# Stage boundaries of a fused four-layer graph network: barriers without the GpSimd drain, and set-up work moved into neighbouring programs

**Trace summary.** The page is one execution under the profiler, slowest core; times in us unless marked ns, Lnnn a source line. Parts: engine busy times, 40 slices in busy tenths (PEclk is TensorE's granted clock), DMA queues, the critical chain, the costliest instruction groups (busy, mean ns, idle before and its releaser), DMA issues. The chain is left out here.

```text
span 4724.6 us, 79487 instructions
## 1 busy us (share of the span) xinstructions
PE 2978.8 (63%) x16421; PEld 2270.8 (48%) x16421; DVE 3249.1 (69%) x8136; ACT 1617.1 (34%) x4109; POOL 3297.4 (70%) x3443
## 2 busy tenths in 40 slices
PE   3355555555356665555758888888856666666666
PEld 2255555555233333333457778778743334334333
DVE  8666666666355555555857777777665888888885
ACT  8311111111145554444413333333222444444442
POOL 5677777777677777774367777777544777777773
PEclk9999999999965555555579999998856898888996
DMA  2233333333366666664178888888522666666662
GB/s 57 44 80 78 78 79 78 78 78 78 88 208 211 215 216 212 211 213 141 55 261 288 282 277 276 276 280 282 181 58 85 182 183 181 184 182 184 181 185 66
DMA packets 666451, 775.94 MB, mean 164 GB/s; under 512 B 259392, under 2 KB 529587, under 8 KB 666388
## 3 DMA queue, kind: packets, MB, share of 16 engines
q1 hardware_dynamic: 404340, 454.83, 31.9%
q0 software_dynamic: 111360, 133.32, 12.5%
q10 hardware_dynamic: 150688, 187.09, 11.0%
HBM read 428.34 MB, written 346.54 MB: 164 GB/s over the span
## 5 line engine op out<-in xcount | busy, mean ns | idle before, releaser
L655 POOL DMA_INDIRECT rec_s<-r_rec,r_place_i x808 | 778.5, 964 | 256.2 <-issue 234.5
L2055 POOL DMA_INDIRECT e_bg<-b_tab,e_idx x808 | 770.0, 953 | 257.7 <-issue 219.4
L1843 POOL DMA_INDIRECT e_feats<-n_tab,e_idx x808 | 762.3, 944 | 246.3 <-issue 239.3
L1587 POOL DMA_INDIRECT e_x<-in_x,e_idx x707 | 681.1, 963 | 237.6 <-issue 214.5
L617 PE MATMUL r_got<-r_seen,r_hot_t 128*128 128x25 f32 x1616 | 379.5, 388 | 417.8 <-issue 293.0
L617 PEld LDWEIGHTS r_got<-r_seen,r_hot_t 128*128 128x128 f32 x1616 | 359.7, 328 | 433.9 <-issue 301.8
L559 DVE SCALAR_TENSOR_TENSOR r_junk<-r_row,key,consts 128x128 bf16<-128x128 int32 x808 | 237.4, 349 | 311.1 <-DMA r_row<-in_src_flat 311.1
L2095 PE MATMUL e_z<-e_h,e_w 128*128 128x512 f32 x404 | 268.7, 752 | 204.7 <-ACT e_h L2115 204.7
L1906 PE MATMUL e_qp<-e_qg,e_same 128*128 128x194 f32 x1616 | 301.6, 341 | 139.4 <-DVE e_prod L1983 96.0
L636 ACT CAST r_hot_t<-r_flip 128x512 f32<-128x512 bf16 x202 | 118.2, 585 | 784.2 <-PE r_flip L602 784.2
L1916 PE MATMUL e_sump<-e_weighted,e_same 128*128 128x194 f32 x1616 | 365.0, 383 | 2.7 <-ACT e_rows L1955 0.2
(11 more groups left out here) (372 smaller groups left out, 7051.1 us busy)
## 6 DMA issues: line engine op xcount, KB each, us to landing
run<-e_rows ACTq DMA_DIRECT2D x404, 256.0 KB
run<-e_rows ACTq DMA_DIRECT2D x101, 784.0 KB
q_rows<-e_zero SPq DMA_DIRECT2D x101, 776.0 KB
e_qg<-q_rows SPq DMA_DIRECT2D x101, 776.0 KB
r_row<-in_src_flat SPq DMA_DIRECT2D x202, 256.0 KB
a_rows<-e_zero SPq DMA_DIRECT2D x101, 512.0 KB
e_ag<-a_rows SPq DMA_DIRECT2D x202, 256.0 KB, 3.7
e_dst<-dst_keys SPq DMA_DIRECT2D x101, 256.0 KB
```

The source lines that it names most:

```text
L655: pool.indirect_dma_start(rec_s, bass.IndirectOffsetOnAxis(place_i[:, ch.s, t:t + 1], 0), rec[:, ch.s, t, :], None).then_inc(sent[ch.s], 16)
L1587: pool.indirect_dma_start(sent_x[:, un.s, q, h, :], None, a["x"], bass.IndirectOffsetOnAxis(idx[:, un.s, h, q:q + 1], 0)).then_inc(got[un. ...
L1843: pool.indirect_dma_start(feats[:, un.s, t, 0:D], None, n_tab, bass.IndirectOffsetOnAxis(idx[:, un.at(four), t:t + 1], 0)).then_inc(got[un ...
L2055: pool.indirect_dma_start(b_g[:, ch.s, t, :], None, b_tab, bass.IndirectOffsetOnAxis(idx[:, ch.s, t:t + 1], 0)).then_inc(got[ch.s], 16)
```

**Starting point.**

| what | value |
|---|---|
| time, median of 3 | 4719.95 us |
| the profiled execution's own time | 4726.4 us |
| its span | 4724.6 us |
| GpSimd (POOL) busy | 3297.4 us, 70% of the span |
| VectorE (DVE) busy | 3249.1 us, 69% |
| TensorE (PE) busy | 2978.8 us, 63% |
| ScalarE (ACT) busy | 1617.1 us, 34% |

**Computes.**

```python
x = _layernorm(x + L0(x, edge_attr_16, src, dst))   # mish(x[src] + e@We + b), summed by dst; MLP
x = _layernorm(x + L1(edge_attr_32, src))           # sum, max, mean of the edges by src; MLP
x = _layernorm(x + L2(x, edge_attr_32, src, dst))   # 2-head attention by dst; MLP
x = _layernorm(x + L3(x, src, dst, edge_weight1))   # silu MLP per edge on x[src], x[dst]; summed by src; MLP
```

**Patch.**

`starts` is no program any more: its VectorE and TensorE parts run inside the sort's program, for the sources at its head and for the destinations after the last chunk. In `load_keys` the source keys come first; the fill of `keep_f` is issued there, and what only the sort needs is waited for in the sort. The small operands of `edges01`, `edges2` and `edges3` join the list of weights that is loaded during the histogram, and the buffers that these stages cleared in programs of their own are cleared in `load_keys` or inside the stage.

```diff
         def end_stage():
-            nc.all_engine_barrier()
+            nc.all_engine_barrier(sem_only=True)
             nc.clear_and_free_semaphores(taken_sems)
             taken_sems.clear()
-            nc.all_engine_barrier()
+            nc.all_engine_barrier(sem_only=True)
...
+        weight_views += [
+            (we[0:16, 0:D], a["L0_We_kernel"]), (we[16:32, D:P], a["L0_We_kernel"]),
+            (be[0:D, :], as_column(a["L0_We_bias"])), (be[D:P, :], as_column(a["L0_We_bias"])),
+            (src_c[:, :], a["src_cols"]), (first_i[:, :], a["dst_first"]),
+            (w3d[:, :], a["L3_eW1"][2 * D:2 * D + 1, :].rearrange("a b -> (a b)").partition_broadcast(P)),
+            (w3m[:, :], a["L3_eW2"]), (w3c[:, 0:1], as_column(a["L3_eb1"])), (w3c[:, 1:2], as_column(a["L3_eb2"]))]
...
         def load_keys():
...
-            with nc.Block() as block:
+            with nc.Block(no_gpsimd_drain=True) as block:
                 @block.sync
                 def _(sp):
                     sp.dma_start(consts[:, :], a["consts"]).then_inc(loaded, 16)
                     sp.dma_start(keys_i[:, 0, :], a["src_cols"]).then_inc(loaded, 16)
-                    sp.dma_start(keys_i[:, 1, :], a["dst_cols"]).then_inc(loaded, 16)
                     sp.dma_start(src_i[:, :], a["src_rows"]).then_inc(loaded, 16)
+                    sp.wait_ge(blank, 4)
+                    sp.dma_start(keep_f.rearrange("(p f) o -> p (f o)", p=P), keep1_f[:, :]).then_inc(inited, 16)
+                    sp.dma_start(keys_i[:, 1, :], a["dst_cols"]).then_inc(rest, 16)
...
-                    dve.wait_ge(loaded, 112)
+                    dve.wait_ge(loaded, 48)
...
         def sort_by_source(inited, rest):
...
                     @block.vector
                     def _(dve):
-                        dve.memset(zero_f[:, :], 0.0)
-                        dve.memset(keep1_f[:, :], 1.0).then_inc(keep1_made, 1)
-
+                        starts_on(dve, 0, src_sums, w[:, 0], copied[0], prefixed[0], chain[0])
+                        dve.tensor_copy(key[:, :], keys_i[:, 0, :])
                         dve.tensor_copy(seen[:, RING - 1, TPC - 1], start[0][:, :]).then_inc(seeded, 1)
+                        dve.wait_ge(rest, 64)
...
+                        dve.wait_ge(final, 1)
+                        starts_on(dve, 1, dst_sums, w[:, 1], copied[1], prefixed[1], chain[1])
...
                     @block.gpsimd
                     def _(pool):
                         pool.wait_ge(inited, 16)
+                        pool.wait_ge(chain[0], MARKS_AT)
                         for b in range(BLOCKS):
                             pool.indirect_dma_start(keep_f, bass.IndirectOffsetOnAxis(mark_i[0][:, b:b + 1], 0),
                                                     zero_f[:, :], None).then_inc(marked, 16)
...
         def edges01():
...
-                with nc.Block() as block:
-                    @block.vector
-                    def _(dve):
-                        dve.memset(zero[:, :], 0.0).then_inc(zeroed, 1)
-                        dve.memset(we[:, :], 0.0).then_inc(zeroed, 1)
-                        dve.wait_ge(zeroed, 2)
-                load([(we[0:16, 0:D], a["L0_We_kernel"]), (we[16:32, D:P], a["L0_We_kernel"]),
-                      (be[0:D, :], a["L0_We_bias"].rearrange("(p o) -> p o", o=1)),
-                      (be[D:P, :], a["L0_We_bias"].rearrange("(p o) -> p o", o=1))], "e0w")
...
         def edges2():
...
-                with nc.Block() as block:
-                    @block.vector
-                    def _(dve):
-                        dve.memset(feats[:, :, :, D:D + 1], 1.0).then_inc(ready, 1)
-                        dve.memset(zero[:, :], 0.0).then_inc(ready, 1)
-                        dve.wait_ge(ready, 34)
-
-                    @block.sync
-                    def _(sp):
-                        sp.dma_start(src_c[:, :], a["src_cols"]).then_inc(ready, 16)
-                        sp.dma_start(first_i[:, :], a["dst_first"]).then_inc(ready, 16)
-                        sp.wait_ge(ready, 34)
...
+                        dve.memset(zero[:, :], 0.0).then_inc(ready, 1)
+                        dve.memset(feats[:, :, :, D:D + 1], 1.0).then_inc(ready, 1)
...
         def edges3():
...
-                load([(w_d[:, :], a["L3_eW1"][2 * D:2 * D + 1, :].rearrange("a b -> (a b)").partition_broadcast(P)),
-                      (w2[:, :], a["L3_eW2"]), (b1[:, :], b1v), (b2[:, :], b2v)], "e3w")
```

More of the change, by code:

```diff
@@ L218, in program @@
             ("e", [D, 2 * P]), ("x", [D, P]), ("a", [P, P]), ("b1", [P, 1]), ("b", [P, D]), ("b2", [P, D])))
+        src_c, first_i = sb("src_c", [P, TILES], I32), sb("first_i", [P, 7], I32)
+        w3d, w3m, w3c = sb("w3d", [P, P]), sb("w3m", [P, P]), sb("w3c", [P, 2])
+        we, be = sb("w0we", [32, P]), sb("w0be", [P, 1])
         weights_in = top.enter_context(nc.semaphore("weights_in"))
@@ L273, in program @@
         early_x = sb("early_x", [P, UNITS, D], F32, early_ctx)
+        q_zero = sb("q_zero", [P, PER * QW], F32, early_ctx)
         sort = ExitStack()
@@ L291, in program @@
         zero_f = sb("zero_f", [P, 1], F32, sort)
-        dst_sums = sort.enter_context(nc.psum_tensor("dst_sums", [P, 512], F32))[:, 0:BLOCKS]
-        iota_p = sort.enter_context(nc.psum_tensor("iota_p", [P, 512], F32))[:, 0:P]
+        sums_bank = sort.enter_context(nc.psum_tensor("key_sums", [P, 512], F32))
+        src_sums, dst_sums = sums_bank[:, 0:BLOCKS], sums_bank[:, 64:64 + BLOCKS]
+        iota_bank = sort.enter_context(nc.psum_tensor("iota_p", [P, 512], F32))
+        iota_p, totals = iota_bank[:, 0:P], iota_bank[:, P:2 * P].rearrange("p (a b) -> p a b", a=2)
         next_in = top.enter_context(nc.semaphore("next_in"))
         def load_keys():
-            loaded, split, made = sem("k_loaded"), sem("k_split"), sem("k_made")
-            with nc.Block() as block:
+            loaded, split, inited, rest = sem("k_loaded"), sem("k_split"), sem("k_inited"), sem("k_rest")
+            made, blank = sem("k_made"), sem("k_blank")
+            with nc.Block(no_gpsimd_drain=True) as block:
                 @block.sync
@@ L304, in _ @@
                     sp.dma_start(keys_i[:, 0, :], a["src_cols"]).then_inc(loaded, 16)
-                    sp.dma_start(keys_i[:, 1, :], a["dst_cols"]).then_inc(loaded, 16)
                     sp.dma_start(src_i[:, :], a["src_rows"]).then_inc(loaded, 16)
+                    sp.wait_ge(blank, 4)
+                    sp.dma_start(keep_f.rearrange("(p f) o -> p (f o)", p=P), keep1_f[:, :]).then_inc(inited, 16)
+                    sp.dma_start(keys_i[:, 1, :], a["dst_cols"]).then_inc(rest, 16)
                     for k in range(2):
-                        sp.dma_start(near[:, k, :], a["dst_after"][1 - k:EP + 1 - k].rearrange("(p f) -> p f", p=P)).then_inc(loaded, 16)
-                    sp.dma_start(x[:, :, :], a["x"].rearrange("(b p) f -> p b f", p=P)).then_inc(loaded, 16)
+                        sp.dma_start(near[:, k, :], a["dst_after"][1 - k:EP + 1 - k].rearrange("(p f) -> p f", p=P)).then_inc(rest, 16)
+                    sp.dma_start(x[:, :, :], a["x"].rearrange("(b p) f -> p b f", p=P)).then_inc(rest, 16)
                     sp.dma_start(next_i[:, :], a["dst_next"]).then_inc(next_in, 16)
@@ L313, in _ @@
                 def _(dve):
+                    dve.memset(keep1_f[:, :], 1.0).then_inc(blank, 1)
+                    dve.memset(zero_f[:, :], 0.0).then_inc(blank, 1)
+                    dve.memset(q_zero[:, :], 0.0).then_inc(blank, 1)
+                    dve.memset(we[:, :], 0.0).then_inc(blank, 1)
                     dve.memset(eps_col[:, :], LN_EPS)
                     dve.memset(two_col[:, :], 2.0)
-                    dve.wait_ge(loaded, 112)
[L317 to L321, removed]
+                    dve.wait_ge(loaded, 48)
+                    dve.tensor_scalar(half_i[:, 0, 0, :], keys_i[:, 0, :], P - 1, None, ALU.bitwise_and).then_inc(split, 1)
+                    dve.tensor_scalar(half_i[:, 0, 1, :], keys_i[:, 0, :], 7, None, ALU.logical_shift_right).then_inc(split, 1)
                     dve.tensor_copy(eye_b[:, :], eye)
@@ L324, in _ @@
                     dve.tensor_copy(iota_p, iota)
[L325 to L333, removed]
+                    dve.wait_ge(split, 2)
+                    dve.tensor_copy(lane[0][:, :], half_i[:, 0, 0, :])
+                    dve.tensor_copy(blk[0][:, :], half_i[:, 0, 1, :])
+                    dve.tensor_scalar(minus_lane[:, :], half_i[:, 0, 0, :], -1.0, None, ALU.mult).then_inc(made, 1)
                     dve.wait_ge(made, 1)
+            return inited, rest
         def source_histogram(sums):
@@ L475, in sort_by_source, with starts_on, link @@
-        def sort_by_source():
+        MARKS_AT = 10
+        def starts_on(dve, k, sums, w, copied, prefixed, chain):
+            links = [0]
+            def link(ins):
+                links[0] += 1
+                ins.then_inc(chain, 1)
```

(114 more changed lines are left out.)

**Predicted.** The prediction took the sort to be bound by GpSimd and the change to act only between stages. Savings at five boundaries summed to 55 us: 4719.95 - 55 = 4665 us, with 4654 to 4682 us as the range.

**After the run.** The edit saved 1.3% of the run time.

The changed kernel takes 4661.45 us, the median of 4 runs (4647.96 to 4662.78), against 4719.69 us for the kernel before (4 runs). The ratio is 0.9871, with a 95% interval of 0.9852 to 0.9889: faster by about 58 us.

A forecast was written before the change was run, and what follows sets the result against it.

The forecast's parts named there:

- What is saved between stages arrives at the end: Whole kernel: bringing GpSimd's first instruction of a stage forward or shortening a hand-over brings the end forward, 55 us in sum.
- The key load: At the start, ahead of the histogram: with three loads waited for and four unpackings moved out, it opens some 8 us earlier.
- Histogram to sort: Between these stages, GpSimd idle 18.86 us: without the drain and with marks started earlier, about 12.5 us go.
- Sort to the first edge stage: At this boundary, 22.46 us idle: drain, destination chain and two small programs leave, 15.5 us go, about 7 us stay.
- Into the attention edges: At the opening of that stage, 14.47 us idle: the drain and the loading program go, about 9.5 us.
- Into the last edge stage: After the last scatter ahead of that stage: the same drain and a small load go, again about 9.5 us.
- Where an edge stage ends: At the ends of edge stages GpSimd has long been done, so nothing was counted as saved.
- The way to a slower end: Last edge stage: TensorE's granted clock stays lower, costing some 100 us, ending near 4765 us; chance of slower 0.04.

**Why the prediction was right, and where it was off.**

The kernel became 58 us faster, 4719.69 to 4661.45 us, because GpSimd waits 57 us less in five hand-overs, the idle times ahead of its first instruction of a stage: 89.6 us before and 32.5 us after. Some 23 us of that is the drain of GpSimd at the ends of programs and in full meetings, some 33 us is set-up work that left the path. Both parts were shown alone: with nothing but the drains taken away the hand-overs were 22.6 us shorter and the ratio to the kernel before was 0.9962; with the drains put back into the changed kernel they were 32.9 us shorter than before and the ratio was 0.9942; all together it was 0.9871. The hand-overs of the two parts add up to 55.5 of 57.2 us; the ratios, 0.38% and 0.58% against 1.29%, add up less closely. The forecast was 55 us less, 4665 us, from five terms. Their errors are +0.8, -0.3, +1.8, +1.3 and -1.4 us and cancel in part, so the sum fits a little better than its terms by luck.

- **What is saved between stages arrives at the end.** It held. The stages open with GpSimd's indirect DMAs, and the sort is bound by them: 808 scatters of 964 ns each before and after. The steady loops took nothing back.
- **The key load, 8 us: 8.8 us.** The first gather starts at 13.75 us instead of 22.52 us. The reason given, fewer loads to wait for and four unpackings less, is only part of it. VectorE is through at 9.95 us, and the engines still wait until 12.1 us for SyncE to issue the last load, so VectorE's own end no longer sets when the histogram opens.
- **Histogram to sort, 12.5 us: 12.3 us.** The idle time went from 18.86 to 6.61 us. Putting the drains back brought 6.4 us of it back, and with them VectorE's 7.91 us at the meeting, which is 1.51 us without the drain; the wait read as the drain was that, but for this rest. The other 5.8 us went with the moved work: `keep_f` is filled ahead now, and there is one meeting less.
- **Sort to the first edge stage, 15.5 us: 17.3 us.** 22.46 us became 5.14 us, where 7 us were expected to stay. The landing of the last scatters and three meetings together took only 2.8 us (the last scatter ends at 1214.43 us, ScalarE begins at 1217.21 us). Of the 17.3 us, 6.1 us are the clearing and loading programs (they came back when these alone were put back) and 6.4 to 6.7 us the drain; what is left is about the length of the chain for the destinations, 4.2 us before, which now runs while GpSimd issues its last scatters.
- **Into the attention edges, 9.5 us: 10.8 us.** The drain is 5.9 to 6.8 us of it, the loading program 5.1 us when it alone was put back.
- **Into the last edge stage, 9.5 us: 8.1 us.** This is the step that was mis-sized. It took the drain to be the same as elsewhere; here it was 4.2 us, in both directions, and the small load 3.9 us. With only the full meetings put back it came to 6.1 us here. Why the drain is shorter wasn't tried.
- **Where an edge stage ends, nothing.** It held for this change, but not because a drain costs nothing where GpSimd is done. With only the full meetings at stage ends put back, the drain fell due there too, and GpSimd's idle time ahead of the last node stage went from 19.9 to 27.2 us. With every drain put back it was 20.7 us: the kernel before didn't pay there since its programs drained GpSimd while the other engines were still at work.
- **The way to a slower end** was a lower granted clock of TensorE in the last edge stage. It didn't come: the mean over that stage was 0.94 after and 0.89 before, over the span 0.838 and 0.824. No run shows its price of some 100 us: in slices of 50 us of that stage, with a mean granted clock from 0.71 to 1.00, GpSimd issued 40 or 41 gathers in each. From its first to its last gather that stage took 1015 us in the profile of after and 1016 us before.

The landing that every hand-over keeps can be read beside the Trainium skill. Its page "DMA: Bandwidth & Descriptors" gives, in the section "Anatomy of one DMA — SWDGE (gpsimd) path", a fixed cost of about 2.0 us for a DMA that GpSimd issues, most of it the receipt of the last write. In the trace of before the groups of GpSimd's DMAs with a landing on record have medians of 2.4 to 3.8 us from issue to landing, so the trace lies somewhat above it. The 2.8 us from the end of the last scatter of the sort to the next stage's first instruction, below, hold the landing and three meetings together; no row separates them.

```profile
1217.21 1.28 ACT L1657 ACT_TABLE_LOAD   x1 [21.14 <-PEq L180]
```

The same page says in "Two DMAs through the same engine are not ordered" that the completion semaphore is the ordering that a kernel's author has: once it has its full count, the data has landed. The changed kernel rests on that, as GpSimd waits for the count of its scatters at the end of the sort. No run here shows what would happen without that wait.

**What to carry to other kernels.**

Look at the idle time of the engine that bounds a stage between its last instruction in one stage and its first in the next, and add it up over the kernel: here 90 us of 4720 lay in five such places, and no share of busy time shows them. If GpSimd already waits for the semaphores of its indirect DMAs, the drain behind them is a cost of its own, here 3.4 to 8.1 us each time all engines waited for it. Take it away everywhere or leave it where the engines are still busy: a drain moved to a later common meeting cost more here than one that was paid early; and load what a later stage needs in an earlier stage, as was done here during the histogram.

**What the runs showed of the hardware that was not expected.**

- GpSimd's drain isn't only a wait for transfers under way: though GpSimd's last gather had been issued 16 us before the stage's last store, a full meeting took 7 us longer (10.4 us instead of 3.5 us from that store to the next stage).
- A kernel with fewer drains was slower than one with all of them: 4706.49 us with full meetings at the stage ends alone, 4693.72 us with full meetings and a drain at the end of every program.
